# V's product in three parts among the attention's turns and scores, exponentials ahead of v's copy, and edge tiles gathered and scattered in pairs

**Profile.** The page is one execution under the profiler, slowest core; times in us unless marked ns, Lnnn a source line. Parts: engine busy times, 40 slices in busy tenths (PEclk is TensorE's granted clock), DMA queues, the critical chain, the costliest instruction groups (busy, mean ns, idle before and its releaser), DMA issues.

```text
span 257.5 us, 4316 instructions
## 1 busy us (share of the span) xinstructions
PE 233.7 (91%) x1864; PEld 130.6 (51%) x1864; DVE 76.0 (30%) x191; ACT 35.5 (14%) x86; POOL 24.2 (9%) x51
## 2 busy tenths in 40 slices
PE   1888999999999998596899998999889999999995
PEld 1544544444445444343777853444435445767873
DVE  4716133313303401405210035000414333212552
ACT  1011101102003001102141000000013332000003
POOL 2714202102102200002000000000000000000100
PEclk9999999999999999868599999999999999999999
DMA  7999999999999999999989999999999993000000
GB/s 249 417 335 422 424 415 425 421 428 418 425 419 428 418 423 421 425 419 425 421 307 415 421 423 424 425 408 412 410 416 427 421 416 150 0 3 1 3 0 31
DMA packets 13395, 88.14 MB, mean 342 GB/s; under 512 B 2112, under 2 KB 2752, under 8 KB 4800
## 3 DMA queue, kind: packets, MB, share of 16 engines
q1 hardware_dynamic: 12512, 87.20, 82.0%
q10 hardware_dynamic: 864, 0.66, 0.8%
HBM read 87.66 MB, written 0.20 MB: 341 GB/s over the span
## 4 chain that ended last, share of the span: by engine, by line
PE 85%; DVE 7%; POOL 2%; issue 2%; ACT 1%; DMA 1%; POOLq 0%; DVEq 0%
PE ACC L401 68%; PE T L401 8%; PE SM L401 4%; PE T L428 2%; POOL pout L347 1%; DMA idx<-in_idx 1%; DVE cols L959 1%; DVE stat L934 1%; PE T L787 1%; ACT cols L1302 0%; DVE to_dst L977 0%; POOL sum L330 0%; PE T L593 0%; PE T L793 0%; PE T L672 0%
## 5 line engine op out<-in xcount | busy, mean ns | idle before, releaser
L401 PE MATMUL ACC<-ring,cols 128*64 128x384 f32 (+3 forms) x576 | 63.4, 398 | 1.6 <-ACT cols L1302 0.8
L401 PEld LDWEIGHTS ACC<-ring,cols 128*64 128x64 f32 (+1 forms) x576 | 31.7, 130 | 27.4 <-issue 19.5
L401 PE MATMUL ACC<-ring,big 128*32 128x192 f32 (+1 forms) x336 | 31.9, 395 | 1.0 <-DVE big L1141 1.0
L401 PE MATMUL ACC<-ring,comb 128*64 128x384 f32 (+1 forms) x208 | 31.9, 456 | 0.0
L401 PE MATMUL ACC<-bias,ident 128*64 128x384 f32 (+4 forms) x142 | 26.2, 435 | 0.0
L347 POOL TENSOR_TENSOR pout<-pin,nhalf 128x1 f32<-128x1 f32 x10 | 7.0, 705 | 199.8 <-DVE pin L943 162.3
L401 PEld LDWEIGHTS ACC<-ring,big 128*32 128x32 f32 (+1 forms) x336 | 16.7, 121 | 15.2 <-issue 12.7
L401 PEld LDWEIGHTS ACC<-ring,comb 128*64 128x64 f32 x208 | 14.2, 137 | 14.6 <-issue 11.8
L401 PE MATMUL ACC<-big,to_dst 128*64 128x384 f32 x64 | 13.4, 508 | 0.1
L401 PEld LDWEIGHTS ACC<-bias,ident 128*64 128x64 f32 (+2 forms) x142 | 9.6, 136 | 7.5 <-issue 6.0
L1258 ACT ACTIVATE cols<-T 128x128 f32<-128x128 f32 x10 | 2.8, 278 | 65.7 <-PE T L428 59.7
(11 more groups left out here) (242 smaller groups left out, 224.1 us busy)
## 6 DMA issues: line engine op xcount, KB each, us to landing
ring<-in_fc SPq DMA_DIRECT2D x16, 1152.0 KB, 24.9
ring<-in_Wt SPq DMA_DIRECT2D x11, 1152.0 KB, 17.7
ring<-in_W1a SPq DMA_DIRECT2D x6, 1152.0 KB, 30.5
ring<-in_W1b SPq DMA_DIRECT2D x6, 1152.0 KB, 29.4
ring<-in_W SPq DMA_DIRECT2D x6, 1152.0 KB, 29.9
ring<-in_Wm SPq DMA_DIRECT2D x4, 1152.0 KB, 19.4
ring<-in_Wg SPq DMA_DIRECT2D x4, 1152.0 KB, 19.7
ring<-in_w SPq DMA_DIRECT2D x4, 768.0 KB, 26.8
```

The lines of the kernel that those rows point to most:

```text
L401: return nc.tensor.matmul(o, lhsT, rhs, start=start, stop=stop)
```

**Old kernel.**

- time, median of 3: 258.87 us
- the profiled execution: its own time, its span: 259.24 us, 257.5 us
- TensorE matmuls busy: 233.7 us, 91% of the span
- VectorE, ScalarE, GpSimd busy: 76.0, 35.5, 24.2 us
- bytes by DMA, mean rate: 88.14 MB, 342 GB/s
- TensorE's part of the chain that ended last: 85%
- q, k and v products end, output product of the attention starts: 100.75 us, 110.67 us
- the 24 matmul records that close V's product: 4.04 us
- TensorE starts on the third chunk of the last message weights: 190.99 us
- first scatter, last work of the edges: 194.28 us, 216.5 us

**Task.**

```python
qkv = nodes @ Wqkv.T + bqkv                       # [64, 2304]
q, k, v = jnp.split(qkv, 3, axis=-1)              # 8 heads of 96
scores = jnp.einsum('nhd,mhd->hnm', q * DH ** -0.5, k)
attn = jnp.einsum('hnm,mhd->nhd', jax.nn.softmax(scores, axis=-1), v).reshape(n, D)
attended = attn @ Wo.T + bo
...
h = jnp.take_along_axis(all_h, node_types[None, :, None], axis=0)[0] + b_type[node_types]
m = jax.nn.relu(jnp.concatenate([h[row], h[col]], axis=1) @ msg_W1 + msg_b1) @ msg_W2 + msg_b2
m = m * ew                                        # a gate per edge
agg = jax.ops.segment_sum(m, col, num_segments=n)
```

**Modification.** V's product is cut into three parts of two 128-row chunks each; the turns of q and k stand behind the first part, the scores behind the second, and the third stands ahead of the wait for the exponentials. ScalarE makes the exponentials before it copies v. The three left gathers that stood inside the last part of the message product stand behind it. The first three tiles are gathered whole, two are scattered, and from there two tiles are gathered and two scattered in turn. `msg` has four buffers in place of three; the banks for gathered tiles stay three.

```diff
+MSGS = 4
...
-        msg = big[:, 0:3 * D].rearrange("p (k c) -> p k c", k=3)
+        msg = big[:, 0:MSGS * D].rearrange("p (k c) -> p k c", k=MSGS)
...
-            def product(acc, stationary, name, turn_name=None, first=False, end=True, width=HALF, per=3, n=NI, layer=None):
+            def product(acc, stationary, name, turn_name=None, first=False, end=True, width=HALF, per=3, n=NI, layer=None, some=None):
 
-                for i in range(n):
+                for i in some or range(n):
...
-                product(ACC[k], chunks(cols), f"W{c}", "nodes")
+                if k < 2:
+                    product(ACC[k], chunks(cols), f"W{c}", "nodes")
+            product(ACC[2], chunks(cols), "Wv", some=(0, 1))
             for k, (src, there) in enumerate(((qrow, q_row), (krow, k_row))):
                 pe.wait_ge(there, 1)
                 for j in range(HJ):
                     last = nc.tensor.transpose(T[k][0:DH, j * P:(j + 1) * P], src[:, j * DH:(j + 1) * DH], ident[:, :])
                 last.then_inc(heads_turned, 1)
+            product(ACC[2], chunks(cols), "Wv", some=(2, 3))
             pe.wait_ge(q_cols, 1)
             pe.wait_ge(k_cols, 1)
...
             last.then_inc(scores_made, 1)
+            product(ACC[2], chunks(cols), "Wv", some=(4, 5))
             pe.wait_ge(probs_made, 2)
...
                 for i in range(3 * (k % 2), 3 * (k % 2) + 3):
-                    if k == 3:
-
-                        pe.wait_ge(pq_left, 1)
-                        gather(i % 3, 0)
...
-                    last = mm(ACC[0][h * N:(h + 1) * N, 0:HALF], to_dst[:, t, :], msg[:, t % 3, h * HALF:(h + 1) * HALF],
+                    last = mm(ACC[0][h * N:(h + 1) * N, 0:HALF], to_dst[:, t, :], msg[:, t % MSGS, h * HALF:(h + 1) * HALF],
...
             for k in range(4):
                 pq_product(k)
-            gather(0, 1)
-            gather(1, 1)
-            for t in range(TE):
-                if t + 2 < TE:
-                    if t > 0:
-                        gather(t + 2, 0)
-                    gather(t + 2, 1)
-                scatter(t)
+            pe.wait_ge(pq_left, 1)
+            for t in range(3):
+                gather(t, 0)
+            for t in range(3):
+                gather(t, 1)
+            scatter(0)
+            scatter(1)
+            for t in range(3, TE, 2):
+                for n in range(t, min(t + 2, TE)):
+                    gather(n, 0)
+                    gather(n, 1)
+                for n in range(t - 1, min(t + 1, TE)):
+                    scatter(n)
...
-                if t >= 3:
-                    dve.wait_ge(scattered, t - 2)
-                v.tensor_scalar(msg[:, t % 3, HALF:D], second[t % 3][:, 0:HALF], gate[:, t:t + 1], 0.0, ALU.mult, ALU.max)\
+                if t >= MSGS:
+                    dve.wait_ge(scattered, t - MSGS + 1)
+                v.tensor_scalar(msg[:, t % MSGS, HALF:D], second[t % 3][:, 0:HALF], gate[:, t:t + 1], 0.0, ALU.mult, ALU.max)\
                     .then_inc(msg_dve, 1)
...
-            act.wait_ge(ring_used, used("Wv"))
-
             act.wait_ge(consts_made, at(CONSTS, "probs"))
-            copy(vrow, ACC[2][:, 0:HALF]).then_inc(v_row, 1)
             act.wait_ge(scores_shift, 1)
             for h in range(2):
                 rows = slice(h * N, (h + 1) * N)
                 a.activation(probs[rows, :, h * N:(h + 1) * N], shifted[rows, :, :], ACT.Exp, scale=DH ** -0.5)\
                     .then_inc(probs_made, 1)
+            act.wait_ge(ring_used, used("Wv"))
+            copy(vrow, ACC[2][:, 0:HALF]).then_inc(v_row, 1)
...
-                if t >= 3:
-                    act.wait_ge(scattered, t - 2)
-                a.activation(msg[:, t % 3, 0:HALF], first[t % 3][:, 0:HALF], ACT.Relu, scale=gate[:, t:t + 1]).then_inc(msg_act, 1)
+                if t >= MSGS:
+                    act.wait_ge(scattered, t - MSGS + 1)
+                a.activation(msg[:, t % MSGS, 0:HALF], first[t % 3][:, 0:HALF], ACT.Relu, scale=gate[:, t:t + 1]).then_inc(msg_act, 1)
```

**After the run.** The edit saved 2.8% of the run time.

The kernel after takes 251.47 us (median of 4 runs, 251.15 to 252.18) against 258.80 us before (4 runs, 258.38 to 259.19). The ratio is 0.972 with a 95% interval of 0.969 to 0.975, so 7.3 us are gained. One execution of the kernel before, of 263.51 us, ran slow beside the experiments and is left out of their ratios.

A forecast was written before the change was run, and what follows sets the result against it. TensorE was taken to bound the kernel where the change acts, with DMA a close second limit. Attention and clock, limited by DMA to 4.9 us, plus 1.0 and 0.5 us at the edges gave 6.4 us: 252.5 us, range 250.3 to 256.3 us.

The forecast's parts named there:

- Waits in the attention: Attention: thirds of V's product remove the 0.87 us wait and leave 0.3 to 0.5 of 1.86 us; gain 2.3 us.
- The clock: Behind the attention's idle time at 103 to 106 us: TensorE's clock stays at 1.00 instead of falling; gain 3.2 us.
- DMA as the next limit: Weight transfers up to the last message chunk: they let TensorE come only 4.9 us earlier; the rest turns into waiting.
- The left gathers behind the message product: Start of the edges: left gathers fill the 0.59 us wait and the one for the rounded halves; about 1.0 us.
- The pairs: Gathers and scatters: pairs of tiles halve the switches, which cost some 0.4 us a tile; counted as 0.5 us.
- The rival way to a slower kernel: Attention and edges: clock still falls, new weight waits near 185 us drop it again; about 260 us, chance of slower 0.03.

**Why the prediction was right, and where its terms were off.**

The prediction was 252.5 us, from 6.4 us of gain; measured are 251.47 us and 7.3 us. The gain has two causes of like size. The new order of gathers and scatters makes 4.1 us: 2.10 us at the start of the edges and 2.02 us by the pairs; with the edge part alone the kernel took 254.61 us, 4.0 us under the kernel before. The attention part makes 3.1 us on top of that, and 3.3 us alone (255.28 us): TensorE no longer idles there, which saves 2.16 us of waits and 2.93 us by the clock, and about 2 us of these 5.1 us are lost again, in the experts and in a wait for late weights.

The sum came out near the truth partly by luck. For the attention with what the transfers leave of it the prediction had 4.9 us, where the runs give 3.1 us, and for the edges 1.5 us, where they give 4.1 us; the two errors work against each other. The mechanisms of waits, clock and transfers were right.

**Waits in the attention, predicted 2.3 us: right, 2.16 us.** The thirds of V's product were to cover the copies of q and k wholly and the softmax's steps all but 0.3 to 0.5 us. The idle time ahead of the scores, 0.87 us, went, and 1.86 us became 0.64 us, a little more than the 0.3 to 0.5 us. The later copy of v delays nothing: the product with v still waits for VectorE, 0.78 us after and 0.79 us before. With v copied ahead of the exponentials instead, that wait was 1.39 us and the kernel took 251.97 us.

**The clock, predicted 3.2 us: right, 2.93 us.** It was to stay at 1.00 once the idle time at 103 to 106 us was gone. It did, and the stage from the product with v to the end of the output product shrank from 11.10 us to 8.17 us. That the idle time is the cause is shown by the kernel before with idle products of the identity in its waits: the stage up to the product with v stayed at 19.59 us, and the next one took 8.16 us. The two levels, 0.50 and 1.00, are 1.2 and 2.4 GHz. The Trainium skill, "TensorE: Matmul & The Clock Gate", section "The HAM clock gate", says that the clock is halved in an idle engine and that activity releases it; these runs agree, with a clock of 0.50 at 108 to 110 us behind the three waits and of 1.00 there without them.

**DMA as the next limit, predicted to leave 4.9 us: the mechanism right, the size off, 3.1 us.** The prediction let TensorE come to the last chunk of the message weights 4.9 us earlier: with the attention of before it would be read at about 189.4 us, and with the change it would have landed by about 184.5 us, 1.7 us before 186.2 us. It landed at 184.97 us and was read at 185.01 us, half a microsecond later. The larger error is in the first time: with the edge part alone the chunk was read at 188.03 us. So 3.0 us were gained there, and 3.1 us between the kernels (254.61 us and 251.47 us). Of the difference between 189.4 us and 188.03 us, 0.8 us is a longer stay at half clock ahead of the experts in the one execution that was read (12.63 us for that stage against 11.83 us), and some 0.5 us is that the left gathers cost more than was thought.

The trace shows the two places of the loss. TensorE was 6.06 us ahead at the experts' first product, 0.87 us of it by that half clock, and 4.88 us ahead at the first message product: 1.18 us went inside the experts, a loss that the prediction does not have. The wait for the message weights was foreseen and is 1.0 us: the same 48 matmul records take 8.97 us after and 7.96 us with the edge part alone. With two thirds of two earlier weight slots not loaded, 1.6 MB, both losses went and the kernel took 249.69 us instead of 251.47 us: both come from the full transfers. What each would cost alone was not separated.

The experts' loss shows as breaks in a stream of matmuls whose weights had landed 3 us before. With 26 matmul records added in the attention of the kernel before, the break in the experts' second product came 26 records earlier in that product, behind record 45 in place of record 71 in the kernel after, so it is tied to a place among TensorE's instructions and not to the weights. The trace shows three transfers of instructions, 0.05 MB, in that stage. The Trainium skill, "Runtime: NRT & Kernel Launch", section "Instruction fetch mechanics", says that each engine's sequencer fetches its instructions in blocks of 16 KiB over a DMA queue of its own; the three transfers of the trace, 0.05 MB together, fit that. That such a block came late behind the weight transfers is inferred from the place of the break and from its absence with fewer bytes; no run here moved the instruction transfers alone.

**The left gathers behind the message product, predicted 1.0 us: right in kind, the size half of the 2.10 us measured.** They now fill the wait for the rounded halves of the message product. What was left out is that a gather costs more among the chunks of the product: 0.55 us there (189.09 to 189.64 us before) and 0.35 us in a row (186.99 to 187.34 us after), and the chunks themselves run longer where a gather stands between them. The edge part alone gains 2.10 us in this stage, the whole change 1.09 us, since it pays the 1.0 us for late weights in the same stage.

**The pairs, predicted 0.5 us: the term most off for its size, 2.02 us.** The prediction found some 0.4 us of overhead a tile beside its eight matmuls, halved the switches, and then counted only 0.5 us. Its own figures would have given 0.2 us a tile, 2.8 us over 14 tiles; measured are 2.02 us (24.94 us to 22.92 us). With one tile gathered and one scattered in turn and the four buffers kept, the stage took 24.95 us and the kernel 253.92 us, so it is the order and not the buffer alone. The weight loads of the gathers and scatters idled 12.2 us in single order and 9.4 us in pairs. How much of the rest is the change of the products' kind, and how much the wait that holds back the weight load, was not separated.

The rival way to a slower kernel, a clock that falls again from new waits near 185 us, did not come: the waits there are 0.8 us at most, TensorE works between them, and the clock stays at 1.00.

**What to carry to other kernels.**

Cut a long independent product into pieces and set them into the waits of a short dependent chain: the wait is saved once, and again as clock in the work behind it, here 2.2 us and 2.9 us. Before counting all of it, ask whether the transfers can follow: here about 2 us were given back to them, a part of it in a place where no wait of the program stands. And where two kinds of product alternate on TensorE, try them in pairs and in rows: twelve fewer switches were worth 2.0 us, and three gathers moved out of a product 2.1 us. Measure each part of a change alone, as a total that fits can hide two terms that are off in opposite ways.

**What the runs showed of the hardware that was not expected.**

- TensorE's clock fell to 0.50 though the engine was not idle throughout: before it fell there were waits of 0.87, 1.86 and 0.79 us with 0.69 and 0.66 us of work between them. With waits of 1.39 and 0.78 us it did not fall there.
- A stream of equal matmuls on weights already landed was broken for 0.5 us while the transfers took 100.3% of the DMA engines' time, and ran through at 99.5% with a shorter queue; over the experts' stage this is 21.44 us against 20.2 us. The break stood behind 71 of 96 records in four kernels and behind 45 in the one with 26 records more ahead of it, so its place is fixed among TensorE's instructions.
- A switch from gathers to scatters and back costs TensorE time although its matmul rows show no idle time: two tiles take 191.34 - 188.31 = 3.03 us in pairs and 2 x 1.70 = 3.40 us singly (195.98 - 194.28 = 1.70 us). The overhead hides in the lengths of the rows.
- The kernel before varied more than the kernel after: spans of 255.8 to 260.1 us at granted clocks of 0.965 to 0.987 in 23 executions, against 249.4 to 250.4 us at 0.992 and 0.993 in 4. A dip of the clock that lasts longer in one execution than in another goes with this: the stage ahead of the experts took 12.63 us and 11.83 us in two kernels whose code is the same up to its end.
